# Attention denominators summed in fours, the fourth chunk added by an accumulating DMA, loops written out and the tail reordered

### What is the reference?

```python
x = x + layernorm(attention(layernorm(x)))        # x: 2048 x 512
x = x + layernorm(layernorm(x) @ (w_ffn * scale).T + bias)

# attention: 16 query heads of 32 dims, one shared k and v head, rotary angles
scores = einsum('bhqd,bkd->bhqk', q, k) * 32 ** -0.5
attn = softmax(scores, axis=-1)                   # over 2048 keys
out = einsum('bhqk,bkd->bhqd', attn, v) @ w_out.T
```

### Which lines change?

A group has four chunk_sums of four chunks instead of six of three, three, three, three, two and two. In groups 0 to 14 GpSimd adds three chunks with two additions and issues a DMA from the ring to chunk_sum that adds the fourth on its way. In the last group GpSimd makes sums 0 and 2 and VectorE sums 1 and 3, each with three additions and no such DMA. STEPS and the units before which VectorE inverts are other ones. Every hardware loop is written out. In the tail, the last two products with ones stand behind the first slot's projection; the low half of the FFN weights is made by GpSimd and not by VectorE; the last group's four inversions stand one in each of slots 2 to 5 and what follows them later; ScalarE has one more square root ahead of the tail.

```diff
-SUM_ENDS = [2, 5, 8, 11, 13, 15]
+SUM_ENDS = [3, 7, 11, 15]
...
-STEPS = ("uuwwtusususussuussus"
-         "uwwususususussususu"
-         "tuuuswwusuusussussus"
-         "wwtsusussuusussusu"
-         "wwusussuusussuussu"
-         "suwwtusussusuussus"
-         "uwuuuswtusususussussu"
-         "usususussuswwtss")
+STEPS = ("uuwwtusussuussuussus"
+         "uwwusussuussuussus"
+         "uwwussuussusususus"
+         "tusuusuwwususussususu"
+         "suwwususususussus"
+         "wwusuutusususususussu"
+         "wwusussuusussususu"
+         "wwtsusususussss")
...
-INV_UNITS = (20, 24, 24, 24)
+INV_UNITS = (26, 36, 39, 41)
...
-        def span(eng, first, last, end, body, start=0):
-
-            first = max(first, start)
-            for i in range(start, first):
-                body(i)
-            if end - last > first:
-                with eng.Fori(first, end - last) as i:
-                    body(i)
-            for i in range(max(first, end - last), end):
+        def span(end, body, start=0):
+
+            for i in range(start, end):
                 body(i)
...
+            def add_four(g, i):
+
+                c, n = SUM_STARTS[i], g * SUMS + i
+                at = chunk_sum[:, i % 2, :]
+                pool.wait_ge(exp_done, HG * (g * KC + c + 2))
+                wait(pool, den_done, n - 1)
+                nc.gpsimd.tensor_tensor(at, ring(c), ring(c + 1), ALU.add).then_inc(two_summed, 1)
+                pool.wait_ge(two_summed, n + 1)
+                pool.wait_ge(exp_done, HG * (g * KC + c + 3))
+                nc.gpsimd.tensor_tensor(at, at, ring(c + 2), ALU.add).then_inc(three_summed, 1)
+                pool.wait_ge(three_summed, n + 1)
+                pool.wait_ge(exp_done, HG * (g * KC + c + 4))
+                nc.gpsimd.dma_start(at, ring(c + 3), accum_op=ALU.add).then_inc(fourth_summed[i % 2], 16)
...
+            pool.wait_ge(wffn_split, 1)
+            pool.wait_ge(pv_done, NG * KC - TAIL)
+            wait_sums(pool, NG - 1, sum_of(KC - TAIL - 1))
+            nc.gpsimd.tensor_tensor(wffn_lo[:], wffn[:], wffn_hi[:].bitcast(F32), ALU.subtract).then_inc(wffn_split, 1)
...
+            nc.scalar.activation(sd[:, 0, 0:1], eps[:], ACT.Sqrt)
...
-                    if isinstance(s, int) and s == LAST_SLOT:
-                        for part in range(INV_PARTS):
-                            invert(NG - 1, part)
+                    if s == FINISH_SLOT:
                         finish(NG - 1)
-                    if isinstance(s, int) and s == LAST_SLOT + 1:
+                    if s == FINISH_SLOT + 2:
                         finish_lo(NG - 1)
...
+                    if 0 <= s - INVERT_SLOT < INV_PARTS:
+                        invert(NG - 1, s - INVERT_SLOT)
...
-            for i in range(SUMS - LATE_TOTALS, SUMS):
-                total(NG - 1, i)
...
+                    if s == 0:
+                        for i in range(SUMS - LATE_TOTALS, SUMS):
+                            total(NG - 1, i)
```

More of the change, by code:

```diff
@@ L51 @@
 FIRST_UNITS = MAXUNITS // 2
-SUM_ENDS = [2, 5, 8, 11, 13, 15]
+SUM_ENDS = [3, 7, 11, 15]
 SUMS = len(SUM_ENDS)
 SUM_STARTS = [0] + [end + 1 for end in SUM_ENDS[:-1]]
-TRIPLES = sum(end - start == 2 for start, end in zip(SUM_STARTS, SUM_ENDS))
 assert SUM_ENDS[-1] == KC - 1 and SUMS % 2 == 0
-STEPS = ("uuwwtusususussuussus"
-         "uwwususususussususu"
-         "tuuuswwusuusussussus"
-         "wwtsusussuusussusu"
-         "wwusussuusussuussu"
-         "suwwtusussusuussus"
-         "uwuuuswtusususussussu"
-         "usususussuswwtss")
+STEPS = ("uuwwtusussuussuussus"
[6 more added lines that the diff above has]
+         "wwtsusususussss")
 LATE_TOTALS = 2
@@ L210, in build @@
         two_summed = sem("two_summed")
-        chunks_summed = sem("chunks_summed")
-        last_two_summed = sem("last_two_summed")
-        last_summed = sem("last_summed")
+        three_summed = sem("three_summed")
+        fourth_summed = [sem(f"fourth_summed{r}") for r in range(2)]
+        last_even_part = sem("last_even_part")
+        last_odd_part = sem("last_odd_part")
+        last_summed = [sem(f"last_summed{r}") for r in range(2)]
         den_done = sem("den_done")
@@ L260, in build @@
         TAIL = PRING // 2
-        LAST_SLOT = 0
+        INVERT_SLOT = 2
+        FINISH_SLOT = INVERT_SLOT + INV_PARTS
         def q_part(t, u):
@@ L305, in wait_sums, with ring @@
         def wait_sums(eng, g, i):
-            if isinstance(g, int) and g == NG - 1:
-                wait(eng, chunks_summed, g * SUMS + i // 2 + 1)
-                wait(eng, last_summed, (i + 1) // 2)
-            else:
[L311 to L327, removed]
+            if g == NG - 1:
+                eng.wait_ge(last_summed[i % 2], i // 2 + 1)
+            else:
+                eng.wait_ge(fourth_summed[i % 2], 16 * (g * SUMS // 2 + i // 2 + 1))
+        def ring(c):
+            return probs[:, c % PRING, :]
         def qkv_ps(slot):
@@ L359, in reload @@
                     load_x(4 * j + u, u)
-            span(sp, 2, 0, NQB, reload, start=1)
+            span(NQB, reload, start=1)
             sp.dma_start(wout[:], w_out_t.rearrange("(k p) n -> p k n", p=P)).then_inc(wout_loaded, 16)
@@ L398, in turn @@
                         fill_max(g + 1, (b + 1) % QBUFS)
-            span(sp, 1, 2, TURNS, turn)
+            span(TURNS, turn)
             sp.dma_start(wffn[:], w_ffn_t.rearrange("(k p) n -> p k n", p=P)).then_inc(e_loaded, 16)
@@ L420, in slots @@
                         sp.dma_start(out_t[:, bass.ds(s - 8, 1), :], o_t[:, u, :]).then_inc(stored[u], 16)
-            span(sp, 2, 2, SLOT_CHUNKS + 1, slots)
+            span(SLOT_CHUNKS + 1, slots)
             for s in stored:
@@ L446, in slots_a @@
                                             ALU.add).then_inc(rotated, 1)
-            span(pool, 1, 0, NQB, slots_a)
+            span(NQB, slots_a)
             def finish(g):
@@ L464, in scale, with add_last @@
                     nc.gpsimd.tensor_tensor(wffn[:, k, :], wffn[:, k, :], scale_b[:], ALU.mult).then_inc(scaled, 1)
+            def add_four(g, i):
[10 more added lines that the diff above has]
+                nc.gpsimd.dma_start(at, ring(c + 3), accum_op=ALU.add).then_inc(fourth_summed[i % 2], 16)
+            def add_last(i):
+                c = SUM_STARTS[i]
+                at = chunk_sum[:, i % 2, :]
+                wait(pool, den_done, (NG - 1) * SUMS + i - 1)
+                for k in range(1, 4):
+                    pool.wait_ge(exp_done, HG * ((NG - 1) * KC + c + k + 1))
+                    if k > 1:
+                        pool.wait_ge(last_even_part, i + k - 1)
+                    add = nc.gpsimd.tensor_tensor(at, ring(c) if k == 1 else at, ring(c + k), ALU.add)
+                    add.then_inc(last_even_part if k < 3 else last_summed[i % 2], 1)
             def turn(j):
@@ L471, in turn @@
                     last = is_group(g, NG - 1)
-                    triples = 0
                     for i in range(0, SUMS, 2 if last else 1):
@@ L477, in turn @@
                             finish_lo(g - 1)
-                        add_chunks(pool, nc.gpsimd, g, i, two_summed, chunks_summed, g * TRIPLES + triples)
-                        triples += SUM_ENDS[i] - SUM_STARTS[i] == 2
+                        if last:
+                            add_last(i)
+                        else:
+                            add_four(g, i)
+                    if FINISH_SUM + (2 if last else 1) >= SUMS and not is_group(g, 0):
+                        finish_lo(g - 1)
                     if last:
@@ L486, in _ @@
             pool.wait_ge(q_turned, TILES)
-            span(pool, 1, 1, TURNS, turn)
+            span(TURNS, turn)
+            pool.wait_ge(wffn_split, 1)
+            pool.wait_ge(pv_done, NG * KC - TAIL)
+            wait_sums(pool, NG - 1, sum_of(KC - TAIL - 1))
+            nc.gpsimd.tensor_tensor(wffn_lo[:], wffn[:], wffn_hi[:].bitcast(F32), ALU.subtract).then_inc(wffn_split, 1)
             def slots(j):
@@ L504, in slots @@
                                                 ALU.add).then_inc(o_ready, 1)
-            span(pool, 1, 1, SLOT_CHUNKS, slots)
+            span(SLOT_CHUNKS, slots)
         @block.scalar
@@ L557, in slots_a @@
                                              ACT.Copy).then_inc(v_taken, 1)
-            span(act, 1, 2, NQB + 1, slots_a, start=-1)
+            span(NQB + 1, slots_a, start=-1)
             act.wait_ge(wout_loaded, 16)
@@ L613, in turn @@
                         take_max(g + 1)
-            span(act, 1, 1, TURNS, turn)
+            span(TURNS, turn)
+            nc.scalar.activation(sd[:, 0, 0:1], eps[:], ACT.Sqrt)
             act.wait_ge(scaled, KE)
@@ L622, in slots @@
                     s = 4 * j + u
-                    if isinstance(s, int) and s == LAST_SLOT + 1:
+                    if s == FINISH_SLOT + 1:
                         round_att(NG - 1)
@@ L647, in slots @@
```

(28 more changed lines are left out.)

### What did one profiled run look like?

One profiled execution on the slowest core, in us unless ns is written; L12 is line 12 of the kernel. 1 busy time (PEld: TensorE's weight loads), 2 busy tenths in 40 slices (PEclk: granted clock), 3 DMA queues, 4 the chain that ended last, 5 costly groups with the idle time before them and its releaser, 6 DMA issues.

```text
span 1113.9 us, 19768 instructions
## 1 busy us (share of the span) xinstructions
PE 1066.1 (96%) x5856; PEld 580.5 (52%) x5856; DVE 849.6 (76%) x1484; ACT 652.2 (59%) x1257; POOL 831.2 (75%) x261
## 2 busy tenths in 40 slices
PE   5999899999999999999999999999999999997995
PEld 5994444444454545454545454544454444336884
DVE  6989877878787878687878687877787787346885
ACT  5540356666666656466657565756575666745654
POOL 1431298989798989698989698989698989762443
PEclk9995699999999999999999999999999999998999
DMA  4140101010101010101010101010101000143531
GB/s 149 57 123 1 29 1 30 1 29 1 30 1 30 1 30 2 32 1 30 1 30 2 33 1 30 1 30 2 32 1 31 1 2 1 39 131 116 189 113 56
DMA packets 36512, 39.60 MB, mean 36 GB/s; under 512 B 5040, under 2 KB 22064, under 8 KB 36400
## 3 DMA queue, kind: packets, MB, share of 16 engines
q1 hardware_dynamic: 36400, 38.23, 12.0%
HBM read 12.78 MB, written 4.19 MB: 15 GB/s over the span
## 4 chain that ended last, share of the span: by engine, by line
PE 85%; DVE 5%; issue 5%; POOL 2%; ACT 1%; DMA 1%; SPq 0%; POOLq 0%; DVEq 0%; ACTq 0%
PE work_ps L922 23%; PE work_ps L867 23%; PE o_ps L931 21%; PE work_ps L841 9%; PE den_ps L942 7%; DVE max_part L676 4%; PE work_ps L831 1%; ACT probs L603 1%; POOL o_t L503 1%; PE o_ps L831 1%; DMA q_op<-neg_t 1%; POOL wffn L464 1%; DMA x_in<-x 1%; POOL chunk_sum L320 0%; DVE rden L747 0%
## 5 line engine op out<-in xcount | busy, mean ns | idle before, releaser
L676 DVE TENSOR_REDUCE max_part<-work_ps 128x1 f32<-128x512 f32 (+1 forms) x992 | 627.0, 698 | 131.4 <-PE work_ps L867 122.3
L609 ACT ACTIVATE probs<-work_ps 128x512 f32<-128x512 f32 x960 | 494.7, 616 | 294.0 <-PE work_ps L922 291.7
L320 POOL TENSOR_TENSOR chunk_sum<-probs 128x2048 f32<-128x2048 f32 x93 | 425.9, 4579 | 137.6 <-ACT probs L609 127.4
L922 PE MATMUL work_ps<-q_op,k_op 98*128 98x512 f32 x1024 | 383.8, 415 | 5.5 <-DMA q_op<-neg_t 2.8
L867 PE MATMUL work_ps<-k_op,q_op 96*128 96x512 f32 x960 | 376.7, 421 | 4.5 <-issue 4.2
L325 POOL TENSOR_TENSOR chunk_sum<-chunk_sum,probs 128x2048 f32<-128x2048 f32 x62 | 284.4, 4587 | 9.1 <-ACT probs L609 5.4
L867 PEld LDWEIGHTS work_ps<-k_op,q_op 96*128 96x128 f32 x960 | 178.7, 190 | 161.5 <-DVE max_part L676 95.8
L931 PE MATMUL o_ps<-probs,v_sb 128*32 128x512 f32 x2048 | 254.0, 602 | 2.0 <-issue 2.0
L922 PEld LDWEIGHTS work_ps<-q_op,k_op 98*128 98x128 f32 x1024 | 191.6, 190 | 123.2 <-ACT probs L609 54.3
L931 PEld LDWEIGHTS o_ps<-probs,v_sb 128*32 128x32 f32 x2048 | 52.4, 109 | 118.5 <-issue 75.3
L942 PE MATMUL den_ps<-chunk_sum,ones 128*32 128x512 f32 x768 | 102.4, 594 | 0.0
(11 more groups left out here) (75 smaller groups left out, 765.0 us busy)
## 6 DMA issues: line engine op xcount, KB each, us to landing
q_op<-q_hi SPq DMA_DIRECT2D x128, 64.0 KB, 2.0
x_in<-x SPq DMA_DIRECT2D x16, 256.0 KB, 2.6
q_op<-q_lo SPq DMA_DIRECT2D x64, 64.0 KB, 2.0
att_t<-q_hi SPq DMA_DIRECT2D x16, 256.0 KB, 3.3
att_t<-q_lo SPq DMA_DIRECT2D x16, 256.0 KB, 3.4
xe_in<-x SPq DMA_DIRECT2D x16, 256.0 KB, 2.9
out<-o_t SPq DMA_DIRECT2D x16, 256.0 KB, 2.3
wqkv<-w_qkv_t SPq DMA_DIRECT2D x4, 288.0 KB, 4.2
```

What stands on the lines that cost most here:

```text
L320: first = on.tensor_tensor(at, probs[:, ring[0], :], probs[:, ring[1], :], ALU.add)
L609: nc.scalar.activation(probs[:, c % PRING, h * QB:(h + 1) * QB], score_room(b, HG * c + h), ACT.Exp, scale=SCALE).then_inc(exp_done, 1)
L676: nc.vector.tensor_reduce(max_part[:, h * UT + u, keys:keys + 1], wide_room(k) if is_group(g, 0) else unit_room(k), AX.X, ALU.max).then_in ...
L922: nc.tensor.matmul(dst, k_op[:, c * P:(c + 1) * P], q_op[:, b, h, :], start=True, stop=True).then_inc(qk_done, 1)
```

### How long did it take before?

| | before |
|---|---|
| time, median of 3 | 1115.96 us |
| the profiled execution: its time, its span | 1115.68 us, 1113.9 us |
| TensorE matmul busy | 1066.1 us (96%) |
| VectorE, ScalarE, GpSimd busy | 849.6, 652.2, 831.2 us |
| mean granted TensorE clock | 0.975 |
| chain that ended last, by engine | PE 85%, DVE 5%, issue 5%, POOL 2% |

### What was expected?

The prediction took TensorE to set the pace in attention. From 1116 us it took 27 (products with ones), 4.5 (tail) and 1 (loops) and added 3.5 (inversions), giving 1087 us, with 1079 to 1100 us to hold 8 times in 10.

### Did it help?

The kernel now needs 2.8% less time.

The changed kernel takes 1084.97 us (median of 4 runs, 1083.48 to 1085.91), beside 1116.42 us before (1114.41 to 1116.95, 4 runs). The ratio is 0.972, with a 95% interval of 0.9702 to 0.9739, so it is about 31.4 us faster. The profiled execution took 1085.91 us with a span of 1083.9 us, 30.0 us less than the span before.

What follows compares the result with a forecast made beforehand.

Steps and rivals of the forecast that it cites:

- Each product with ones is worth 0.86 us, 26 us in 15 groups: Attention, groups 0 to 14: two fewer products with ones per group on TensorE, 0.86 us each, bring 26 us.
- The adding DMA takes 6 to 9 us and has 9: Attention: the 1 MB transfer adding the fourth chunk takes 6 to 9 us, mostly fitting the about 9 us it has.
- VectorE's inversions between dense units cost 3.5 us: Attention: VectorE's four inversions among densely packed units cost tenths of a microsecond per group, 2 to 5 us in all.
- The last group gains 1 us: Last attention group, without units and waiting on ScalarE in places: fewer products with ones bring 1 us.
- Writing out the loops is worth 1 us at most: Hardware loops: writing them out gains 1 us at most, since groups inside the loop already run without gaps.
- Moving work out of the tail's start is worth 4 to 5 us: Tail: moving VectorE's weight split and four inversions out of TensorE's 7.0 us wait for the first normed tile gains 4 to 5 us.
- The strongest case on the other side: Attention: an adding DMA of 12 us or more delays TensorE 3 us or more per group; about 1130 us; slower: 0.09.

### Why was the prediction right, and where it was not?

The prediction was 1087 us, 29.4 us less than before; the kernel takes 1085.0 us, 31.4 us less. The main cause of the gain is that TensorE, which sets the pace in attention, makes two products with ones fewer in each group, and that GpSimd can supply the larger sums since a DMA adds every fourth chunk. A group falls from 54.1 to 52.5 us with TensorE busy in all of it, or all but 0.4 us, both times. The order of the steps and the places of the inversions changed together with the sums, and no run parts them; but one product with ones takes TensorE 0.97 us in the trace (334.21 to 335.18 us), so that two of them cover the whole step. With the loops alone written out the kernel took 1112.0 us; with the sums, the order of steps and the times of inversion changed as well, but the old tail, 1088.7 us; with all of the change 1085.0 us. So the parts, taken in this order, are worth 4.2, 23.3 and 3.7 us.

- *Each product with ones is worth 0.86 us, 26 us in 15 groups.* Right, and a little low. From the kernel with written-out loops to the one with the new sums and the old tail the 15 groups went from 816.8 to 788.9 us, 27.9 us. A steady group went from 54.25 to 52.47 us, 0.89 us for each product and 26.7 us in 15 groups; the rest lies in a few groups that were longer with the old sums.
- *The adding DMA takes 6 to 9 us and has 9.* Right, with less room than it sounds. It landed in 7.0 us (6.9 to 9.3). The product that reads the sum began 13 us or more after the issue for most sums, but only 8.0 to 8.7 us after it for the last sum of a group. No wait of TensorE or ScalarE in the changed kernel's trace is put down to it. The Trainium skill (DMA: Bandwidth & Descriptors, on the anatomy of a DMA from GpSimd) fits 2.0 us plus bytes over 436 GB/s, which makes an estimate of 4.4 us for 1 MB. The trace does not agree for this adding transfer between two places of SBUF: 7.0 us. With GpSimd adding the fourth chunk instead, the kernel took 1165.4 us and GpSimd set the pace, at 58.0 us a group.
- *VectorE's inversions between dense units cost 3.5 us.* Wrong: no cost shows. In two successive groups of the changed kernel TensorE was busy for 52.60 of 52.60 and 52.46 of 52.46 us, so that it waited for no inversion there.
- *The last group gains 1 us.* Wrong: it lost. Under the old tail the stretch from its start to the projection grew from 51.1 to 53.4 us with the four sums. That is one trace of each; with six sums and the old order the stretch took 48.9 to 51.1 us in three traces, so the direction is clear and the size is not. In the changed kernel three additions in a row to one sum on GpSimd ended 46.5 us after its start, the loads of the projection's input waited for them, and TensorE was idle for 6.1 us. GpSimd's timeline in the changed kernel (start, duration, and how many instructions):

```profile
919.49 4.57 POOL L472 TENSOR_TENSOR chunk_sum<-probs 128x2048 f32<-128x2048 f32 x1 [1.79 <-ACT probs L620]
924.20 9.32 POOL L472 TENSOR_TENSOR chunk_sum<-chunk_sum,probs 128x2048 f32<-128x2048 f32 x2
933.47 3.35 POOL L436 TENSOR_TENSOR o_sb<-o_sb,rden 128x512 f32<-128x512 f32 x1
939.71 6.11 POOL L472 TENSOR_TENSOR chunk_sum<-probs 128x2048 f32<-128x2048 f32 x1 [2.89 <-PE den_ps L967]
945.96 11.14 POOL L472 TENSOR_TENSOR chunk_sum<-chunk_sum,probs 128x2048 f32<-128x2048 f32 x2
957.07 3.31 POOL L441 TENSOR_TENSOR q_lo<-o_sb,q_hi 128x512 fp32r<-128x512 f32 x1
```

  The loads of the projection's input began at 957.17 us, and the first product at 961.37 us. With the old six sums and the old order in the last group the kernel took 1083.3 us (1079.1 to 1087.1), too widely spread to tell from 1085.0.
- *Writing out the loops is worth 1 us at most.* Wrong in its reason as well as in its size: it is worth 4.2 us (1112.0 us with that alone), and 6.7 us inside attention. It was argued from two groups inside one pass of the loop, which do run without a gap. The cost sat where the loop jumps back: three groups of 57 to 58 us instead of 54.1, with TensorE and VectorE both idle and waiting for nothing that the trace shows. Written out, these three took 54.2 to 54.3 us. The gain is not the whole excess of 10 us, as two other groups grew to 55.7 us. The Trainium skill (Runtime: NRT & Kernel Launch, Instruction fetch mechanics) says that a taken branch to code outside the fetched window stalls until that code is there. The idle time of both engines at the jump agrees, with 3 to 4 us in each of the three groups; no row shows the fetching itself.
- *Moving work out of the tail's start is worth 4 to 5 us.* Nearly right: 3.7 us (1088.7 against 1085.0). The wait of 7.0 us for the first normed tile disappears as forecast; one of 3.6 us for the first tile of the norm behind it is there instead. Up to the third addition into x the new order gained 6.4 us on the old one, and behind it 3.1 us went back. Of these, 2.6 us lie between the third and the fourth addition (7.5 us instead of 4.9): TensorE had stood idle for 6.1 and then for 3.6 us, and from 978.0 to 983.4 us its granted clock was 0.50, that is 1.2 and not 2.4 GHz. Only 0.5 us is left for the inversions, whose slots grew from 6.0 to 6.4 and 7.2 us while the slots behind them shrank to 5.6. With the inversions two slots later the long slots moved along and the time stayed (1085.5 us).

That the sum came out within 2 us is in good part luck, since the errors cancelled. Gains were put too low by 3.2 us for the loops and 1.9 us for the products in attention, and 3.5 us of cost did not exist; against that stand some 3.3 us in the last group (a loss of 2.3 us for a gain of 1), 0.8 us in the tail, and 2.6 us at the very end of the span that were not counted at all. The strongest case on the other side, a DMA of 12 us or more, did not come about.

### What carries over to other kernels?

Where one engine is busy in a whole stretch and another has no room for the work that would relieve it, an adding DMA can carry the work, if its landing time (7 us for 1 MB here, up to 9.3) fits between the last input and the first reader. Check every reader in its order: three of four here began some 13 us or more after the issue, and the fourth 8.5. Before costing a hardware loop at nothing, measure a period across a jump back and not only inside a pass. What happens once, such as a last group, a tail or work moved out of a wait, needs its own account of the engine it lands on, and of the clock that TensorE has after a wait.

### What did the runs show of the hardware?

- The attention group behind a jump back of a hardware loop (a body of three groups) was 3 to 4 us longer than its neighbours, three times out of three, with idle time on TensorE and VectorE at once; with the loops written out these groups had their neighbours' length.
- A DMA from GpSimd that adds 1 MB from SBUF to SBUF landed in 7.0 us, and its issue held GpSimd for 0.87 us.
- After TensorE had waited 6.1 us and again 3.6 us, its granted clock was 0.50 in the stretches behind the waits; the same slot's products took 5.9 us so, and 4.6 us where the granted clock was 1.00 again some 3 us sooner.
- When GpSimd and VectorE add SBUF tiles at the same time, either or both can slow down: the addition of 128x2048 took 6.1 and 6.4 us instead of 4.6 on GpSimd, and of VectorE's six in the last group the shortest took 2.29 us and the longest 6.4 us. GpSimd's product of 128x512 took 3.35 us there, against a median of 1.28 us over the groups. The Trainium skill (GPSIMD Engine Reference, Key points) says that the two share their SBUF interfaces and contend when VectorE has two SBUF inputs; these rows agree.
- With 60 adding DMAs of 1 MB in the kernel the span ended 2.6 us later behind its last output than without them (6.4 to 6.5 against 3.7 to 3.8 us, four kernels each); one adding DMA of 16 KB did not do this. The cause is open.
